# Shared down product one step behind its gate and up products in a fused vision-transformer kernel

## What was changed

The down product of an item, VectorE's copy of it and the store of it move from a lag of 7 to a lag of 8 steps (the store from 8 to 9). Their places within a step stay. `shT` has two buffers, used by even and odd items; the second one takes the place of four row constants of the first stage, which are put into one tile of the same size. ScalarE's wait before it overwrites `sh_g` now also covers the first two chunks of an item.

```diff
-        tok_b = sb("tok_b", [P, DIM])
-        ln2_g = sb("ln2_g", [P, DIM])
-        ln2_b = sb("ln2_b", [P, DIM])
-        proj_b = sb("proj_b", [P, DIM])
+        a_rows = sb("a_rows", [P, 4 * DIM])
+        tok_b, ln2_g, ln2_b, proj_b = (a_rows[:, n * DIM:(n + 1) * DIM] for n in range(4))
...
-        shT = in_work_b.take([P, KS, H * P])
+        shT = [in_work_b.take([P, KS, H * P]), a_rows[:].rearrange("p (k m) -> p k m", k=KS)]
...
-        B_STEPS = [("fc1", 1), ("xxT", 2), ("gu", SHARED_LAG), ("o", 3), ("count", 4), ("down", SHARED_LAG),
+        B_STEPS = [("fc1", 1), ("xxT", 2), ("gu", SHARED_LAG), ("o", 3), ("count", 4), ("down", SHARED_LAG + 1),
                    ("v", 2), ("u", 2), ("fc2", 1),
                    ("n2T", 0), ("xmT", 3), ("mix", 2), ("router", 3)]
...
-            pipeline(sp, B_TURNS, B_PER, [(load_h1, 0), (load_experts, 0), (store_shared, SHARED_LAG + 1), (store_h3, 4),
+            pipeline(sp, B_TURNS, B_PER, [(load_h1, 0), (load_experts, 0), (store_shared, SHARED_LAG + 2), (store_h3, 4),
...
                 for c in range(KS):
                     made(act, g, "gu", j, c)
-                    if c >= 2:
-                        was_read(act, g, "gu", j, c - 2)
+                    was_read(act, g, "gu", *((j, c - 2) if c >= 2 else (j - 1, KS - 2 + c)))
...
-                    dve.tensor_tensor(shT[:, c, :], sh_g[:, c % 2, :], ps[:, b_bank("gu", j, c), H * P:2 * H * P],
+                    dve.tensor_tensor(shT[j % 2][:, c, :], sh_g[:, c % 2, :], ps[:, b_bank("gu", j, c), H * P:2 * H * P],
...
-                (slot_tables, 4), (shared_out, SHARED_LAG),
+                (slot_tables, 4), (shared_out, SHARED_LAG + 1),
...
-                    ins = tokens_out(b, t * DIM, lambda k: shT[:, k, t * P:(t + 1) * P], lambda k: sh_d[:, k, :],
+                    ins = tokens_out(b, t * DIM, lambda k: shT[j % 2][:, k, t * P:(t + 1) * P], lambda k: sh_d[:, k, :],
```

## What the kernel has to compute

```python
h = tok(x)                                  # layernorm, patch embedding, layernorm
h = h + attention(layernorm(h))             # 16 heads over the 64 patches of an image
h = h + ffn(layernorm(h))                   # silu(h @ w1 + b1) @ w2, dequantised weights
h = h + gated_toeplitz(layernorm(h))        # silu(x @ u) * mix(silu(x @ v)), then o
x = layernorm(h)
...
topk_idx, tw = _route(x, router_w, bias)    # 4 of 16 experts for each token
routed = ...                                # each expert: silu(x @ gate) * (x @ up) @ down
sh = jax.nn.silu(x @ sh_gate_w) * (x @ sh_up_w) @ sh_down_w      # shared expert, hidden width 512
h = h + (routed + sh)
```

## Where the time went without the edit

| what | value |
|---|---|
| time, median of 3 runs | 1473.29 us |
| profiled execution: time, span | 1475.53 us, 1473.8 us |
| TensorE (PE) busy | 1382.8 us, 94% of the span |
| VectorE (DVE) busy | 766.9 us, 52% |
| ScalarE (ACT) busy | 634.3 us, 43% |
| GpSimd (POOL) busy | 684.4 us, 46% |
| mean granted TensorE clock | 0.972 of full speed |
| first and last multiply into `shT` start | 540.5 us, 1020.0 us |
| first matmul of the routed stage | 1025.05 us |

### Its profile

One profiled execution on the slowest core, in us unless ns is written; L12 is line 12 of the kernel. 1 busy time (PEld: TensorE's weight loads), 2 busy tenths in 40 slices (PEclk: granted clock), 3 DMA queues, 4 the chain that ended last, 5 costly groups with the idle time before them and its releaser, 6 DMA issues. The chain is left out here.

```text
span 1473.8 us, 31063 instructions
## 1 busy us (share of the span) xinstructions
PE 1382.8 (94%) x10512; PEld 1210.5 (82%) x10512; DVE 766.9 (52%) x2184; ACT 634.3 (43%) x1314; POOL 684.4 (46%) x903
## 2 busy tenths in 40 slices
PE   7999999984999999999999999988999999999990
PEld 6888888873787788888888888767999999999990
DVE  5778777752256865555555554653333333333330
ACT  1665666552233233333333332212555565555550
POOL 5445444421344755454444443540555555555552
PEclk9999999995999999999999999999999999999995
DMA  8432232204200211111111111263555555555558
GB/s 311 156 129 90 89 100 96 103 15 153 115 15 31 77 45 50 47 55 54 50 46 46 46 43 47 80 222 97 89 100 100 97 98 99 99 100 96 100 86 126
DMA packets 87887, 132.43 MB, mean 90 GB/s; under 512 B 12896, under 2 KB 73440, under 8 KB 87008
## 3 DMA queue, kind: packets, MB, share of 16 engines
q1 hardware_dynamic: 52128, 84.88, 17.8%
q0 software_dynamic: 31040, 41.96, 16.5%
q10 hardware_dynamic: 4608, 4.20, 0.8%
HBM read 77.90 MB, written 57.29 MB: 92 GB/s over the span
## 5 line engine op out<-in xcount | busy, mean ns | idle before, releaser
L1664 PE MATMUL ps<-fc_w 128*128 128x128 f32 x2304 | 280.9, 275 | 0.3 <-ACT fc_w L989 0.3
L1664 PEld LDWEIGHTS ps<-fc_w 128*128 128x128 f32 x2304 | 268.7, 192 | 0.5 <-ACT fc_w L989 0.5
L1391 DVE TENSOR_TENSOR uv_w<-uv_w,ps 128x256 f32<-128x256 f32 x144 | 60.6, 421 | 259.2 <-ACT uv_w L1007 259.2
L849 POOL DMA_INDIRECT out<-o_w,work x72 | 111.9, 1554 | 133.6 <-DVE o_w L1400 130.7
L999 ACT ACTIVATE fc_w<-expert_gu 128x1024 f32 x144 | 152.2, 1057 | 38.0 <-issue 38.0
L849 POOL DMA_INDIRECT odd_out<-o_w,work x72 | 112.0, 1556 | 94.7 <-DVE o_w L1400 88.0
L831 POOL DMA_INDIRECT rows_dram<-work,to_rows x128 | 128.1, 1001 | 51.2 <-issue 51.2
L1681 PE MATMUL ps<-expert_d,uv_w 128*128 x576 | 148.3, 380 | 0.2 <-DVE uv_w L1391 0.2
L764 POOL TENSOR_TENSOR b_var<-b_mv,eps_col 128x2 f32<-128x2 f32 x48 | 9.8, 204 | 255.7 <-DVE b_mv L1142 255.5
L1548 PE MATMUL ps<-work,sh_gu 128*128 128x256 f32 x512 | 118.6, 392 | 4.6 <-DVE work L1219 4.6
L1548 PE MATMUL ps<-expert_d,fc_w 128*128 128x256 f32 x512 | 116.5, 386 | 2.3 <-ACT expert_d L938 2.3
(11 more groups left out here) (203 smaller groups left out, 2610.6 us busy)
## 6 DMA issues: line engine op xcount, KB each, us to landing
work<-rows_dram SPq DMA_DIRECT2D x144, 144.0 KB, 2.6
expert_gu<-in_x SPq DMA_DIRECT2D x32, 384.0 KB, 3.7
expert_gu<-in_xT SPq DMA_DIRECT2D x32, 384.0 KB, 3.1
h_dram<-work ACTq DMA_DIRECT2D x32, 128.0 KB, 1.7
work<-h_dram SPq DMA_DIRECT2D x32, 128.0 KB, 2.8
out<-work SPq DMA_DIRECT2D x32, 128.0 KB, 2.4
odd_out<-work SPq DMA_DIRECT2D x32, 128.0 KB, 2.4
expert_d<-in_expert_d SPq DMA_DIRECT2D x1, 4096.0 KB, 14.4
```

The costliest lines, as they stand in the source:

```text
L849: pool.indirect_dma_start(out if j % 2 == 0 else odd_out, bass.IndirectOffsetOnAxis(ap=xg[:, j % XG, ID:ID + 1].bitcast(I32), axis=0), y[: ...
L1391: dve.tensor_tensor(hT[:, j % G].rearrange("p k t -> p (k t)"), act_g[:, j % G, :], ps[:, b, FE:2 * FE], ALU.mult).then_inc(d_read["gu"], 1)
L1664: ins = pe.matmul(ps[:, b, c * P:(c + 1) * P], w_now[:, j % 2, k, c * P:(c + 1) * P], xgT[:, j % G, k, :], start=(k == 0), stop=(k == KD - 1))
```

## Measured

The kernel needs nearly the same time, 0.16% more.

The changed kernel takes 1476.81 us (1472.85 to 1478.42, 22 runs), the kernel before 1474.32 us in 22 runs. The ratio is 1.0016, with an interval of 1.001 to 1.0023: slower by 2.4 us, where 2.8 us less were forecast. The profiled execution took 1477.8 us, its span is 1476.1 us.

What follows compares the result with a forecast made beforehand. The prediction took TensorE to bound the second stage. Three drain waits removed, 3 x 0.93 = 2.8 us, with the other terms moving, staying or cancelling, took 1473.3 us to 1470.5 us, range 1467.8 to 1473.4.

Steps and rivals of the forecast that it cites:

- Three waits of 0.93 us go, 2.8 us in all: Pipeline drain: TensorE's idle 0.93 us ahead of three down products goes, starting the routed stage 2.8 us earlier.
- The first wait, of 1.22 us, only moves: Drain, ahead of 978.79: it joins the 2.89 us wait for VectorE's copy, making one idle piece of about 4.1 us.
- One down product less at the front and one more at the end cancel: Second stage: one down product leaves the full front, one follows the last gate and up product; 3.72 us each way.
- Between 700 and 800 us, where TensorE is always busy, no wait can be removed: Second stage: TensorE is busy 100.00 of 100 us at full clock, so the change acts only where the pipeline drains.
- The way to a slower kernel: Front's 3.72 us vanish waiting for another engine, the end's added product is paid in full: 1474.2 us; slower 0.07.

## Looking back

### Why the prediction was wrong

**Main cause.** The measured loss comes from a wait of TensorE for its own instructions, at the start of the second pass of its loop in the second stage. The change takes 32 instructions (the matmuls and weight loads of the first down product) from in front of that loop, so its code lies elsewhere. Before, the second pass fetched 2 blocks of instructions from 700 to 900 us; in the changed kernel it fetched 11, so what had been kept from the first pass had to be fetched again. The stretch at the start of that pass grew from 7.90 to 14.62 us, by 6.72 us. With 16 transposes in idle time that put the loop back to its old place, and all else of the change kept, the stretch was 7.90 us again and the kernel took 1469.83 us against 1472.83 us for the kernel before, timed beside it. With the loop of the kernel before moved by the same 32 instructions and nothing changed besides, the stretch grew to 14.75 us and the kernel took 1480.46 us against the same 1472.83 us. Why one place lets the code be kept and another doesn't, the runs don't say.

**Three waits of 0.93 us go, 2.8 us in all: right in kind, too small in size.** In the changed kernel no down product waits in the drain. With the stall taken out, the ratio to the kernel before was 0.998 (0.997 to 0.9989), 3.0 us less; with the loop written out, 0.9985 (0.9975 to 0.9995), 1.8 us less. 2.8 us lies in both intervals. The traces give more. A removed wait brought 1.09 us between starts and not 0.93 (from a gate and up product to the down product behind it 995.16 - 985.40 = 9.76 us before, 996.37 - 987.70 = 8.67 us after), since the rows now overlap (the product ahead ends at 987.70 + 8.83 = 996.53 us by the trace, the down product starts at 996.37 us). With 3.5 us won at the front and a drain 0.13 us shorter in spite of its added product (39.52 us against 39.65 us from the gate and up product at 987.70 us, before at 985.40 us, to the routed stage), the change alone is worth 3.7 us in the traces. That lies in the first of the two intervals (1.6 to 4.4 us) and at the edge of the second (0.7 to 3.7 us).

**The first wait, of 1.22 us, only moves: right.** It became one idle piece of 4.28 us with the 2.89 us behind it; about 4.1 were forecast. What ends it is VectorE's copy, behind its own chain of tables.

**One down product less at the front and one more at the end cancel: wrong, and this is the step that failed.** Their durations do cancel. The changed kernel's lead grew at the front from 542.32 - 540.57 = 1.75 us to 549.68 - 544.38 = 5.30 us, which is the product's 3.5 us, and at the end the added product takes 1022.77 - 1019.32 = 3.45 us. But the prediction counted the product as time only. It is also 32 instructions ahead of a loop, and that had a price of 6.72 us.

**Between 700 and 800 us, where TensorE is always busy, no wait can be removed: true, but not enough.** The prediction went on from there to the drain alone as the place where the change acts. Full busy time and a full clock show that nothing can be gained in a stretch, not that nothing can be lost there.

**The way to a slower kernel.** It was named as a wait that swallows the 3.7 us won at the front, giving 1474.2 us. The lead was indeed lost in a wait, but one for instructions and not for another engine, and larger.

**The sum that this gives, and what stays open.** By the traces the change loses 6.7 us and wins 3.7 us: 3.0 us slower, where the timed runs say 2.4 us (1.5 to 3.4). The profiled span of the changed kernel is 2.3 us longer than that of the kernel before. Two differences that aren't the change's doing, of -1.7 and +0.8 us, account for the rest. In that execution the second stage began 361.72 - 359.40 = 2.3 us earlier, of which 0.6 us were lost again by 540 us, where the lead was 1.75 us; the kernel before with its loop moved began it at 358.84 us, the changed kernel with the loop written out at 361.59 us. And 0.8 us went near 925 us, where both kernels wait 3.08 us for VectorE, since the 36 matmuls behind that lasted 1.11 + 9.16 us instead of 0.66 + 8.76 us. This comes with and without a stall: the first four lasted 1.11 us also in the changed kernel with filler, which doesn't stall, and 0.67 us in the kernel before with filler, which does. What stays open is a smaller gap between traces and times. By the ratios of the timed runs, taking the stall out brought 5.3 us with the filler and 4.6 us with the loop written out, not 6.7 us. Each kernel was traced in one execution, so whether the stall is as long, or there at all, in every execution isn't known.

**The clock's part.** Length, busy time of PE, PEld, DVE, ACT and POOL, granted clock, DMA share and GB/s between 715 and 735 us, first in the changed kernel, then in the kernel before:

```profile
715.00:735.00 20.00, 15.94 (x96) 13.37 (x95) 12.82 (x42) 8.24 (x17) 13.72 (x24) 0.83 0.17 62
...
715.00:735.00 20.00, 20.00 (x127) 17.68 (x126) 10.53 (x33) 8.62 (x18) 9.31 (x15) 1.00 0.10 38
```

The two waits of 2.11 and 1.95 us are the only idle time there. In slices of 1 us the granted clock was 1.00 until the end of the first wait, 0.50 from 722 to 728 us, and 1.00 again from 729 us. So the stall costs its 4.06 us and about 2.5 us more in matmuls that ran in part at the lower of the two clock levels (9.66 us instead of 7.15 us).

**The branch back.** The Trainium skill, page "Runtime: NRT & Kernel Launch", section "Instruction fetch mechanics", says that a taken branch to code outside what is held forces a fetch before execution can go on, while straight code is fetched ahead. The runs agree: 4.06 us of waits at the branch back, none with the loop written out. The same section gives blocks of 16 KiB, and the profile's queue moves 0.11 MB in 7 packets, about 16 KB each. It also speaks of a window of 2 pages, and gives TensorE 128 KiB of instruction memory; eight such blocks is the estimate from these two figures of that section. Here the measurement decides against two for TensorE: the first pass of the loop fetched 6 blocks from 540 to 700 us, and the second pass of the kernel before, over the same code, 2 blocks from 700 to 900 us, so at least four were kept.

### What to carry to other kernels

An edit that adds or removes instructions ahead of a loop moves the loop's code, and if a pass just reuses what the pass before has fetched, that can cost or bring more than the edit itself: here 6.7 us lost against 3.7 us won. So look, after each such edit, for idle time of TensorE with the releaser "issue" at the start of a loop's second pass, and compare the packets of the instruction queue by pass. To judge an edit by itself, time it with filler in idle time that puts the loop back, or with the loop written out, and look at the trace of that version too: the same filler made the kernel before stall. A ratio of 1.0016 here was one of 0.998 with a fetch stall laid over it.

### What the runs showed of the hardware

- TensorE keeps most of the fetched code of a loop of four steps (39.26 us each) for the next pass, but only in some places: moved by 32 instructions either way, the kernel before stalls. 32 earlier it lost 6.85 us (waits of 2.53 and 1.26 us), 32 later 4.33 us (one wait of 2.57 us).
- In the five traces with the loop there is nothing in between: the three whose second pass stalls fetch 3 or 4 blocks from 700 to 740 us and 7 from 740 to 900 us, the two whose second pass doesn't fetch 0 or 1, and 1.
- After the first waits the fetching doesn't show: in the stalling kernels TensorE is busy for 160.00 of 160 us at a granted clock of 1.00 from 740 to 900 us.
- Taking away a wait of 0.93 us ahead of a down product brought 1.09 us between the starts.
